# Leaving the weight casts out of the barrier that follows the loads

## What was changed

`awcast` is split into three semaphores (`awq`, `awo`, `awb`), each load of a weight slice waits for the group of its own matrix, and the first barrier leaves these groups and `fcst` out of what GpSimd waits for. The order of all DMAs in both queues is as before, and so is every later barrier.

```diff
-    def barrier(self):
+    def barrier(self, exclude=()):
...
             own = [(n, self.cnt[n]) for n, o in self.owner.items()
-                   if o == eng and self.cnt[n] > 0]
+                   if o == eng and self.cnt[n] > 0 and n not in exclude]
...
-    for s_ in ("gcst", "fcst", "awcast"):
+    for s_ in ("gcst", "fcst", "awq", "awo", "awb"):
         k.sem(s_, "g")
...
+            fam = {"aqm": "awq", "aqr": "awq", "akm": "awq", "akr": "awq",
+                   "avT": "awq", "aoT": "awo", "bqT": "awb", "bkT": "awb",
+                   "bvT": "awb", "boT": "awb"}
             for n in scw:
-                k.dma("g", scw[n], ap[n].rearrange("a p c j -> a p (c j)"), "awcast")
+                cast_mat[n] = k.dma("g", scw[n],
+                                    ap[n].rearrange("a p c j -> a p (c j)"), fam[n])
+            for n in scw:
+                cast_mat[n] = k.tok(fam[n])
...
-        cast_tok = ("awcast", k.cnt["awcast"])
-        pre["cast_tok"] = cast_tok
+        pre["cast_tok"] = cast_mat.get(mats[-1])
...
             t = k.dma("y", pre["wsl"][slot][:], scw[mats[mi]][c], f"aw{slot}",
-                      waits=[wfree.get(slot), cast_tok])
+                      waits=[wfree.get(slot), cast_mat[mats[mi]]])
...
     emit_load()
-    k.barrier()
+    k.barrier(exclude=("awq", "awo", "awb", "fcst"))
```

More of the change, by code:

```diff
@@ L322, in build_nc @@
     ident_tok = [None]
+    cast_mat = {}
     def emit_load():
```

## What the kernel has to compute

```python
N_HEAD, S, H = 16, 2048, 1024                        # x is (8, 2048, 1024), float32

def attn_a(x):                                       # attn_b: no rope, a causal window of 256
    q, k, v = ((x @ w.T).reshape(B, S, N_HEAD, d) for w in (w_q, w_k, w_v))
    q, k = _apply_rope(q, cos, sin), _apply_rope(k, cos, sin)
    coefs = softmax(einsum('bqhd,bkhd->bhqk', q, k) / sqrt(d))
    coefs = where(causal, coefs, 0.0)
    return einsum('bhqk,bkhd->bqhd', coefs, v).reshape(B, S, H) @ w_o.T

def ffn(x):                                          # 16 experts of width 256, 4 chosen, and a shared one
    shared = (silu(x @ shared_gate_w.T) * (x @ shared_up_w.T)) @ shared_down_w.T
    h = silu(einsum('sc,ech->esh', x, gate_w)) * einsum('sc,ech->esh', x, up_w)
    return shared + einsum('esh,ehc->sc', h * combine.T[:, :, None], down_w)

x = x + attn_a(layernorm(x))
x = x + ffn(layernorm(x))
x = x + attn_b(layernorm(x))
x = x + ffn(layernorm(x))
```

## Baseline

| what | value |
|---|---|
| time, median of 2 runs | 5897.47 us (5853.15 to 5941.8) |
| profiled execution, its own time | 5854.06 us |
| span of its slowest core (core 1) | 5852.2 us (cores: 5822.5 to 5852.2) |
| TensorE matmul busy | 4012.7 us (69%) |
| VectorE busy | 1829.3 us (31%) |
| ScalarE busy | 1218.6 us (21%) |
| chain that ended last: another core or an unknown queue | 10% of the span |

### Its profile

The page is one execution under the profiler, slowest core; times in us unless marked ns, Lnnn a source line. Parts: engine busy times, 40 slices in busy tenths (PEclk is TensorE's granted clock), DMA queues, the critical chain, the costliest instruction groups (busy, mean ns, idle before and its releaser), DMA issues.

```text
span 5852.2 us, 49246 instructions; the slowest of 8 cores (5822.5 to 5852.2 us)
## 1 busy us (share of the span) xinstructions
PE 4012.7 (69%) x17616; PEld 1572.8 (27%) x17616; DVE 1829.3 (31%) x2863; ACT 1218.6 (21%) x1494; POOL 10.0 (0%) x23
## 2 busy tenths in 40 slices
PE   0000477777777755898989884676655589898988
PEld 0000122222222122343434331222212234343433
DVE  0000544434334253212121215555555321212121
ACT  0000144444444511101010112333331110101010
POOL 0000000000000000000000000000000000000000
PEclk9999688888888877899999996888877789899998
DMA  9999000000000012333333330000001133233334
GB/s 131 126 109 121 0 19 10 1 10 10 10 3 1 1 34 65 110 117 115 134 114 134 119 126 6 6 11 6 8 0 34 68 109 137 104 134 115 133 112 165
DMA packets 73065, 404.65 MB, mean 69 GB/s; under 512 B 8416, under 2 KB 9056, under 8 KB 44416
## 3 DMA queue, kind: packets, MB, share of 16 engines
q1 hardware_dynamic: 70480, 342.72, 16.9%
q0 software_dynamic: 2352, 58.79, 9.0%
HBM read 451.87 MB, written 67.11 MB: 89 GB/s over the span
## 4 chain that ended last, share of the span: by engine, by line
PE 59%; DVE 17%; another core or an unknown queue 10%; ACT 6%; issue 5%; DMA 2%; DVEq 0%; POOL 0%; ACTq 0%; SPq 0%; POOLq 0%
PE PPa L1135 10%; PE PPb L1142 8%; PE P L1186 8%; ACT ebuf L739 4%; PE P L1175 4%; PE P L534 4%; PE PPa L1099 3%; PE PPb L1106 3%; PE P L789 3%; DMA sgsu<-sgsu_bf 2%; DVE nacc L590 2%; PE P L639 2%; DVE dinv L840 2%; PE P L545 2%
## 5 line engine op out<-in xcount | busy, mean ns | idle before, releaser
L1135 PE MATMUL PPa<-xn,eg 128*128 128x512 bf16 x2048 | 586.2, 438 | 0.1
L1142 PE MATMUL PPb<-xn,eg 128*128 128x512 bf16 x2048 | 521.0, 400 | 0.0
L739 ACT ACTIVATE ebuf<-PPa,bias_sb 128x1024 bf16<-128x1024 f32 x344 | 382.4, 1112 | 632.7 <-PE PPa L724 632.6
L1149 DVE TENSOR_TENSOR t2b<-silu_t,PPb 128x512 bf16<-128x512 bf16 x256 | 176.0, 688 | 915.6 <-PE PPb L1142 915.6
L1186 PE MATMUL P<-hh,dw 128*128 128x512 bf16 x2048 | 452.5, 379 | 0.0
L371 PE MATMUL PPa<-xn,ones_bf 128*128 128x512 bf16 x64 | 32.3, 504 | 590.8 <-ACT xn L363 590.8
L739 ACT ACTIVATE ebuf<-PPb,bias_sb 128x1024 bf16<-128x1024 f32 x344 | 381.9, 1110 | 101.7 <-PE PPb L724 92.2
L1147 ACT ACTIVATE silu_t<-PPa 128x512 bf16<-128x512 f32 x256 | 152.9, 597 | 1135.3 <-PE PPa L1135 1135.3
L534 PE MATMUL P<-xn,w 128*128 128x512 bf16 x1024 | 275.5, 417 | 98.9 <-DVE nacc L590 30.4
L789 PE MATMUL P<-ebuf,zv 128*66 128x512 bf16 x480 | 206.0, 429 | 145.3 <-DVE aout L862 73.1
L1142 PEld LDWEIGHTS PPb<-xn,eg 128*128 128x128 bf16 x2048 | 215.4, 105 | 293.4 <-issue 92.1
(11 more groups left out here) (158 smaller groups left out, 4167.1 us busy)
## 6 DMA issues: line engine op xcount, KB each, us to landing
eg<-expgu_bf SPq DMA_DIRECT2D x128, 1024.0 KB, 4.9
sgsu<-sgsu_bf SPq DMA_DIRECT2D x128, 512.0 KB, 3.5
dw<-dwcc_bf SPq DMA_DIRECT2D x64, 1024.0 KB, 6.1
sd<-sd_bf SPq DMA_DIRECT2D x64, 512.0 KB, 3.5
expgu_bf<-expgu POOLq DMA_DIRECT2D x4, 4096.0 KB, 425.9
x<-xin SPq DMA_DIRECT2D x8, 1024.0 KB, 133.7
sgsu_bf<-sgsu POOLq DMA_DIRECT2D x1, 8192.0 KB, 292.7
dwcc_bf<-dwcc POOLq DMA_DIRECT2D x1, 8192.0 KB, 556.7
```

The costliest lines, as they stand in the source:

```text
L739: e.activation(dst, src, AF.Exp, bias=bias_ap[:, 0:1], scale=0.125),
L1135: e.matmul(P[pp][:], eg_sl[sl][:, (h2 * 8 + ccx) * 128:(h2 * 8 + ccx) * 128 + 128], sb["xn"][:, ccx * S + q0:ccx * S + q0 + QCA], start=(c ...
L1142: e.matmul(P[2 + pp][:], eg_sl[sl][:, 2048 + (h2 * 8 + ccx) * 128:2048 + (h2 * 8 + ccx) * 128 + 128], sb["xn"][:, ccx * S + q0:ccx * S + q ...
L1149: tm = k.prd("v", 2 + pp, lambda e, pp=pp: e.tensor_mul(t2b[pp][:], silu_t[pp][:], P[2 + pp][:]), waits=[ts, t2_free[pp]])
```

## On the chip

Faster: a run takes 1.6% less time than it did.

The time fell from 5853.4 us (median of 10 runs) to 5761.8 us (median of 11), 91.7 us less. In some executions the cores of a die show a lower granted clock and the time is longer; the ratio, 0.984 (95% interval 0.9825 to 0.985), and the times of the experiments leave these out, and without them the medians are 5852.4 and 5760.5 us. The forecast was 5769 us in a range of 5735 to 5810. The profiled execution took 5754.5 us, its slowest core 5752.9 us.

A forecast was written before the change was run, and what follows sets the result against it. The casts' end was taken to set the K projection's start, at about 585 us instead of 670.0. With all behind it unchanged, 670 - 585 = 85 us and 5854 - 85 = about 5769 us, range 5735 to 5810.

The forecast's parts named there:

- the wait of 248 us leaves the barrier: First barrier: LayerNorm starts at 319 us, ends near 414; worth 248 us alone, most of it not expected to arrive.
- a load pays by rows, not by bytes: Loads beside the casts: 128 rows cost 34 to 39 us whatever their size, inferred from x and the identity.
- the pace of the loads: Attention's first loads: four before the slices take about 145 us; pair Q's slices land at about 500 and 535 us.
- the forecast's picture: TensorE does the Q projection early, stands still, and begins the K projection at about 585 us instead of 670.0.
- how much the loads slow the casts: GpSimd's casts beside the attention's loads: some 7 per cent slower, ending near 580 to 585 us instead of 566.
- strongest way to a larger gain: Small weight rows pass the casts in much less than 36 us; attention starts at 414 us, time about 5606; over 2% faster: 0.22.

## Afterwards

### Why the prediction was right, and where a step of it was off

**The main cause.** The change lets LayerNorm end 246.6 us earlier (414.95 instead of 661.57 us), and 153.8 us of that are given back at once: the rope tables, the mask and the attention's first weight slices are now loaded while the casts still run, at about 40 us a load, and TensorE stands still 171.2 us before its first projection instead of 17.4. The net of 92.8 us is the measured 91.7 us. With the casts of the experts' weights held back until those loads had landed, and nothing else changed, the first projection followed LayerNorm directly and the kernel took 5597.0 us, 246.4 us less than before the change: the part that was lost came back.

**Right: the wait of 248 us leaves the barrier, and is not the gain.** The forecast set LayerNorm's end at 414 us (measured 414.95) and the gain at 85 us (measured 91.7), because the casts' end would set the start of the second (K) projection. It did: the last cast landed at 577.4 us, `akr` (the slice that the K projection waits for) at 578.5, and that projection began at 578.67 instead of 670.0, 91.3 us earlier.

**Right: a load pays by rows, not by bytes.** The forecast inferred it from two durations, 34 us for 1 MB of x and 38.9 us for 64 KB of the identity. Behind the barrier 512 KB took about 40 us and 64 KB 38.5. With the casts written in rows of 4 and 8 KB (3597 packets in 258 us instead of 912, the same megabytes) a load took 6 to 12 us once they were under way, and the kernel 5581.2 us. With two rows of the selection matrix loaded instead of 128, the second slice of the first projection landed 34 us sooner after the first load's issue.

The arithmetic fits. In the traces each load of 128 rows is 144 packets, 8 rows and one more on each of 16 DMA engines (the eight loads of x and the identity made 1296). From 367.3 to 569.6 us after the change, in which five loads landed, the casts (q0) and the loads (q1) moved equally many packets (packets, MB, share of 16 engines):

```profile
q0 software_dynamic: 720, 21.50, 95.7%
q1 hardware_dynamic: 720, 1.63, 4.0%
```

That is 45 turns on an engine in 202.3 us, 4.5 us each, and 9 x 4.5 = 41 us a load. In short rows 3597 packets of casts are 225 on an engine in 258 us, 1.15 us each, and 9 x 1.15 = 10 us. So an engine takes the two queues' packets in turn, one for one. The Trainium skill's page "DMA: Bandwidth & Descriptors", section "Queues, rings and completion order", says that each engine "round-robins between the queue rows it has work for, at *packet* granularity"; the equal counts agree. The page gives such a packet as typically about 9 to 17 descriptors, single orders to move bytes; that size these runs do not show. In groups of nine a load of two rows would still cost a whole turn, and the run with two rows saved 34 of the 38.5 us.

**Off: the pace of the loads.** The step "the slices of the first projection (pair Q) land at about 500 and 535 us", so that "TensorE does the Q projection early, stands still", failed: they landed at 525.3 and 569.6. It reckoned about 36 us a load, between 38.9 us for the identity and 34 us for one of x, the wait of 272.1 us divided by eight. But the first load of x met engines that the casts had hardly reached (by 8 us the casts had moved 15 packets, the loads 163). The first and the eighth load of x before the change (issues of 0 to 1.2 and of 6.5 to 8 us; us to landing):

```profile
x<-xin SPq DMA_DIRECT2D x1, 1024.0 KB, 7.0
...
x<-xin SPq DMA_DIRECT2D x1, 1024.0 KB, 273.6
```

Issued at 1.1 and 6.2 us, they landed at 8.1 and 279.8, so the seven loads beside the casts took 38.8 us each, as long as the identity. At 38.8 us the second slice would have come at about 553 us, which is half of what the forecast missed; the other half is that six loads from 320.4 us on took 41.5 us each (38.5 to 46.9), and why stays open. So Q was not done early but only 9 us before K. The total hardly felt it, since K had to wait for the casts' end anyway: the run with two rows of the selection matrix has the forecast's picture (Q at 531, then 34.5 us of standstill, K at 571) and takes 5750.0 us, 93.4 us less than before, much as the change.

**Off: how much the loads slow the casts.** Forecast 7 per cent, an end at 580 to 585 us; measured 577.4 instead of 566.4, about 4 per cent of the 247 us behind the barrier. The loads' own packets took 5.1 per cent of the engines' 258 us, 13 us. The earlier end is the 6 us by which the gain was underestimated.

**The other side.** The forecast's strongest way to a larger gain, loads that pass the casts quickly and a time of 5606 us, is not what the change gives, but its size was right: it is what came when the casts were held back (5597.0 us) or written in short rows (5581.2 us).

How far the start of the K projection alone explains the times (both against the kernel before, in us; the starts from one trace of each kernel, against 670.0 us throughout, the times against the kernel before on the same chip):

| kernel | K projection starts earlier by | time lower by |
|---|---|---|
| the change | 91.3 | 91.7 |
| with two rows of the selection matrix instead of 128 | 98.6 | 93.4 |
| with four slices, and the tables, merged into one load each | 202.5 | 184.9 |
| with the experts' casts after the first loads | 252.3 | 246.4 |
| with the casts in short rows | 267.8 | 262.2 |

All that lies behind that point keeps its length within 6 us, but for 18 us in the merged loads, of which there is one execution; 12.9 us of these are a second wait of TensorE, for the merged slices of the next channel chunk, and the rest was not traced.

**What part of the change did it.** With the barrier left as changed but all ten attention casts on one semaphore again, the kernel took 0.984 of the time before, as with the whole change: the split of the semaphores does nothing here.

### What to carry to other kernels

When a barrier is relaxed so that work can start while bulk transfers go on, cost the first small loads behind it at the price they have beside those transfers: their rows per DMA engine times the length of a bulk packet (here 9 x 4.5 us), and not at the few us that they took when the queue was empty. A load seen earlier in the same trace beside the same traffic gives that price, read from one landing to the next: a wait over several loads, divided by their number, comes out too low when the first of them met empty engines (here 34 instead of 38.8 us). Loads of very different bytes and equal rows show whether it goes by rows. Three cures were measured: let the bulk transfer wait for the urgent loads, give it shorter rows, or merge the urgent loads into longer rows. They took 246, 262 and 185 us off the kernel before, against 92 us for the change as it stands.

### What the runs showed of the hardware beyond expectation

Cutting the later casts' packets from 29 KB in the mean to rows of 4 and 8 KB (7.5 KB in the mean) cost them almost nothing: the last landed 570.1 us after its issue, against 567.7, while the loads beside them came three to seven times as fast.

Issuing a DMA also held up the issuing queue once enough rows waited. In the timeline of SyncE after the change (start, length) the first eight loads take about half a microsecond each to issue, and each of the five behind them 26.5 to 37.3 us, somewhat less than the 38.5 to 46.9 us from one landing to the next:

```profile
324.01 0.55 SPq L80 DMA_DIRECT2D w<-akr_bf  x1
324.60 26.51 SPq L80 DMA_DIRECT2D w<-avT_bf  x1
351.15 36.03 SPq L80 DMA_DIRECT2D w<-aqm_bf  x1
387.23 34.96 SPq L80 DMA_DIRECT2D w<-aqr_bf  x1
```

It goes by rows rather than by loads: with two rows of the selection matrix instead of 128, the ninth load was issued at once and the tenth was the first to be held up.

```profile
320.08 0.55 SPq L80 DMA_DIRECT2D w<-avT_bf  x1
320.67 26.96 SPq L80 DMA_DIRECT2D w<-aqm_bf  x1
```

Here it cost nothing, as SyncE had no other work until 646 us.
